# Order of the 32x32 block products in the delta stage of a decoder kernel: tile by tile instead of the four diagonal tiles in turn

## What was changed

The two loops of `block_products` change places. The products, their operands, their PSUM places and the increments are the same; eight products in a row now use the same diagonal tile of the array, where before each product used the next tile.

```diff
             def block_products(bank, left, right, done):
 
-                for m in range(NT * NH // 2):
-                    for n in range(NU):
-                        r = slice(BLK * n, BLK * (n + 1))
+                for n in range(NU):
+                    r = slice(BLK * n, BLK * (n + 1))
+                    for m in range(NT * NH // 2):
                         mm = nc.tensor.matmul(bank[r, m, :], left[r, m, :], right[r, m, :], start=True, stop=True, skip_group_check=True)
                         if m == NT * NH // 2 - 1:
                             mm.then_inc(done, 1)
```

## The program it belongs to

```python
def _delta_rule(q, k, v, beta, c=32):
    q = _l2norm(q); k = _l2norm(k)
    v = v * beta[..., None]
    kb = k * beta[..., None]
    ...                                   # split into n = L // c chunks
    attn = -(kb @ jnp.swapaxes(k, -1, -2)) * strict_low
    def row_body(i, a):
        upd = jnp.einsum('...k,...kj->...j', a[..., i, :], a)
        return a.at[..., i, :].add(jnp.where(col < i, upd, 0.0))
    attn_inv = jax.lax.fori_loop(1, c, row_body, attn) + jnp.eye(c)
    u = attn_inv @ v
    w = attn_inv @ kb
    def step(S, xs):
        q_i, k_i, u_i, w_i = xs
        attn_loc = jnp.einsum('bhid,bhjd->bhij', q_i, k_i) * incl_low
        u_i = u_i - w_i @ S
        o_i = q_i @ S + attn_loc @ u_i
        return (S + jnp.swapaxes(k_i, -1, -2) @ u_i, o_i)
    ...
```

## Where the time went without the edit

| | value |
|---|---|
| time, median of three runs | 1488.09 us |
| the profiled execution: its own time, span | 1495.01 us, 1493.2 us |
| TensorE (PE) busy, weight loads (PEld) busy | 1083.5 us (73%), 684.3 us (46%) |
| VectorE, ScalarE, GpSimd busy | 713.5 us, 526.2 us, 169.5 us |
| mean granted TensorE clock | 0.833 of full speed |
| L300 matmuls into bkB (2048 records) | 35.3 us busy, 28.8 us idle before them, "issue" |
| L300 matmuls into bkC and bkD (2048 records) | 38.3 us busy |

### Its profile

The page is one execution under the profiler, slowest core; times in us unless marked ns, Lnnn a source line. Parts: engine busy times, 40 slices in busy tenths (PEclk is TensorE's granted clock), DMA queues, the critical chain, the costliest instruction groups (busy, mean ns, idle before and its releaser), DMA issues. The chain is left out here.

```text
span 1493.2 us, 28452 instructions
## 1 busy us (share of the span) xinstructions
PE 1083.5 (73%) x12238; PEld 684.3 (46%) x12238; DVE 713.5 (48%) x1703; ACT 526.2 (35%) x786; POOL 169.5 (11%) x130
## 2 busy tenths in 40 slices
PE   4787777777375965966867465345687799999997
PEld 2455544443254855756657333123455543333332
DVE  2457667886843142152142226654467744334243
ACT  1355666656221021021211122322365553333332
POOL 1111111100212030030030111211011000000000
PEclk9999999998695885776877756556699989999999
DMA  5523232220030000000030310611132000000000
GB/s 153 106 65 65 59 68 60 60 44 2 7 120 4 8 15 4 7 15 3 22 51 2 103 32 29 139 44 22 32 67 65 2 1 0 1 7 7 0 8 7
DMA packets 42304, 56.30 MB, mean 38 GB/s; under 512 B 3386, under 2 KB 38971, under 8 KB 39363
## 3 DMA queue, kind: packets, MB, share of 16 engines
q1 hardware_dynamic: 42178, 54.48, 15.7%
HBM read 39.79 MB, written 14.68 MB: 36 GB/s over the span
## 5 line engine op out<-in xcount | busy, mean ns | idle before, releaser
L869 DVE TENSOR_REDUCE mx<-bkA 128x4 f32<-128x512 f32 (+1 forms) x192 | 200.5, 1044 | 125.4 <-PE bkA L798 89.0
L1029 ACT ACTIVATE wide<-bkB 128x1024 f32<-128x1024 f32 x192 | 163.0, 880 | 102.6 <-PE bkB L835 70.9
L2119 ACT ACTIVATE pair<-bkB,MW 128x512 f32<-128x512 f32 x128 | 86.8, 687 | 166.9 <-PE bkB L2005 139.1
L2075 DVE TENSOR_TENSOR pair<-pair,bkA 128x1024 f32<-128x1024 f32 x64 | 77.6, 1219 | 126.7 <-PE bkA L2013 126.7
L2005 PE MATMUL bkB<-XT,MW 128*128 128x512 f32 x256 | 126.8, 617 | 0.0
L2025 PE MATMUL bkC<-pair,MW 128*128 128x512 f32 x256 | 121.4, 597 | 5.9 <-DVE pair L2075 5.9
L2025 PEld LDWEIGHTS bkC<-pair,MW 128*128 128x128 f32 x256 | 46.5, 189 | 64.6 <-issue 44.0
L822 PE MATMUL bkB<-nmT,sel 64*128 64x256 bf16 (+1 forms) x768 | 73.1, 270 | 0.3 <-ACT nmT L1021 0.3
L2005 PEld LDWEIGHTS bkB<-XT,MW 128*128 128x128 f32 x256 | 43.2, 188 | 45.8 <-issue 45.8
L790 PE MATMUL bkA<-ops 48*128 48x256 bf16 (+1 forms) x384 | 38.2, 282 | 32.0 <-DVE mx L869 26.8
L702 PE MATMUL bkD<-W,wide 128*128 128x128 f32 x16 | 4.5, 434 | 74.1 <-DVE wide L1604 74.1
(11 more groups left out here) (328 smaller groups left out, 2025.0 us busy)
## 6 DMA issues: line engine op xcount, KB each, us to landing
stack_scratch<-ups SPq DMA_DIRECT2D x24, 384.0 KB, 2.5
ops<-stack_scratch SPq DMA_DIRECT2D x84, 64.0 KB
pair<-stack_scratch SPq DMA_DIRECT2D x84, 64.0 KB
ops<-in_taps SPq DMA_DIRECT2D x2, 2048.0 KB, 11.2
MW<-in_MW SPq DMA_DIRECT2D x4, 1024.0 KB, 17.3
ops<-stack_scratch SPq DMA_DIRECT2D x12, 192.0 KB
pair<-stack_scratch SPq DMA_DIRECT2D x12, 192.0 KB
W<-in_W SPq DMA_DIRECT2D x1, 2179.0 KB, 8.8
```

What stands on the lines that cost most here:

```text
L869: nc.vector.tensor_reduce(mx[:, b, qt, :, 2 * u:2 * u + 2], bkA[:, :, 0:2 * kw].rearrange("q a (h k) -> q a h k", h=2), AX.X, ALU.max).the ...
L1029: nc.scalar.activation(pT[:, n % 2, kt, :, 0:wd], bkB[:, kt, :, 0:wd], ACT.Exp, scale=SCALE).then_inc(sem("A.exp"), 1)
L2075: nc.vector.tensor_tensor(hT[:, n % 2, :, :], hr[:, n % 2, :, :], bkA[:, n % 2, :].rearrange("p (o t) -> p o t", o=1).to_broadcast([P, HID ...
L2119: nc.scalar.activation(hr[:, n % 2, f, :], bkB[:, n % 2, f, :], ACT.Relu, bias=mw("eb1")[:, 2 * (n % NE) + f:2 * (n % NE) + f + 1]).then_i ...
```

## Timing with the edit

The kernel now needs 3.5% more time.

The changed kernel takes 1545.34 us (median of 4 runs, 1539.66 to 1554.99) against 1491.28 us for the kernel before (4 runs, 1487.3 to 1505.68). The ratio of the times is 1.0351, 95% interval [1.0258, 1.0444]: slower by about 54 us.

The account below looks back on a forecast made before the run. The prediction took TensorE alone to bound the four delta stretches before L300. Their 64 batches, each losing 1.6 us after stalls absorb part, add 102 us, all on the path, giving 1590 us, range 1496 to 1630.

Parts of the forecast that it names:

- The time on one tile: In the four delta stretches before L300, a record of 32 columns on one tile takes 53 ns at 1.2 GHz.
- No overlap once a tile has a row of eight: In the delta stretches, eight products in a row use one tile without overlap; a batch takes 3.4 us instead of 1.82.
- The weight loads stay hidden: In the delta stretches, weight loads add no time; if not hidden on one tile, the kernel takes above 1620 us.
- Stalls for instructions absorb a part: TensorE's instruction stalls in the delta stretches absorb part of each batch's loss: 1.6 us instead of 2.5 us.
- the forecast case: The delta stretches run at a granted clock of 0.50, 1.2 GHz, and the kernel takes 1590 us.
- its rival: TensorE without pauses gets 2.4 GHz in the delta stretches, 27 ns a record: 1492 us; within 2% had chance 0.23.

## Review

### Why the prediction was right in direction and range, and what it mis-sized

**The main cause.** Float32 products of 32x32 on one diagonal tile of the array are bound by streaming their 32 columns: at the 1.2 GHz granted in these stretches a record starts every 53.3 ns on one tile, two records to a product. Before, four tiles worked at once and records came every 13.3 ns, in bursts with waits for instructions between them; eight products in a row on a tile take most of that concurrency away. A batch of 64 records rose from 1.79 to 2.69 us, the four stretches from 114.4 to 172.1 us, and the kernel's median by 54 us. With two tiles in turn the kernel was as fast as with four (ratio 1.0033 [0.9982, 1.0085]). With 64 columns streamed per load on one tile, records came 106.7 ns apart and the kernel took 1710 us, so it is the stream that binds and not the load.

The Trainium skill's TensorEngine Tiling (Array Packing), Key Properties, says that different tiles can load weights and multiply in parallel. The trace agrees: 13.3 ns a record on four tiles, 53.3 ns on one.

**The time on one tile: right.** The prediction took 211 ns for 128 columns at the same clock and read 53 ns for 32. The trace shows 53.3 ns.

**No overlap once a tile has a row of eight: wrong, and this is the mis-sized term.** The prediction gave a batch 64 x 53 ns = 3.4 us, +1.6 us, and +102 us in all. The batch took 2.69 us, +0.90 us, and 64 of them +57.7 us. The next tile's train starts when the old one has three of its 16 records left to start, so a train has a period of 667 ns instead of 16 x 53.3 = 853 ns; the 256 trains save 48 us between them. That this leaves just the 54 us of the medians is in part luck: the stretches lost 57.7 us, because they had taken 114.4 us and not the 116 us reckoned from one of them, and because the last train of each is not overlapped; outside them the profiled executions differ by 11 us the other way. With four products in a row the trains of eight started every 240 ns instead of 427, again with three records left, and the kernel lost only 0.7%. The overlap is a fixed few records: it weighs more the shorter the run on one tile.

**The weight loads stay hidden: right at 1.2 GHz.** With 64 columns in place of 32 for each load the pace of one tile was 106.7 ns in place of 53.3, so the load adds nothing. The prediction's own ground for it, 113 ns for records with 128-column weights as "about the load alone", is not shown by that row, which times no load by itself.

**Stalls for instructions absorb a part: right.** Before, TensorE's matmuls waited 50.7 us at L300 for instructions; after, only the four waits ahead of the stretches are left. Every one of the 29 stalls inside the stretches of the kernel before ended 1.2 to 1.6 us after a 16384-byte packet of instructions had landed. Had the change met a train without stalls (0.85 us a batch), it would have cost 1.8 us a batch and not 0.9. But the prediction read the line "issue 129.3 us, 62 times" as stalls of the engine alone. That line adds the weight-load queue to the matmul queue, and holds 23.8 us that the first loads of the four stretches waited and that have nothing to do with the supply.

**The clock: the forecast case held, and its rival did not.** The fear was that a TensorE without pauses is granted 2.4 GHz and makes up the loss. It was busy in every one of 38 us and stayed at 0.50. Started at full clock by dense full-array products put ahead of the stretch, it fell to 0.50 within about 5 us in each of the four stretches, again while busy without a break. The rival's pace at full clock, 27 ns a record, was near: at 2.4 GHz a batch took 1.63 us, 25 ns a record, which is under the 28 ns at which instructions came. The Trainium skill's TensorE: Matmul & The Clock Gate, "What's actually happening", ties the clock to how busy TensorE has been recently. This trace does not agree if busy is the profile's busy time: that was 100% at 0.50. What in a train of 32x32 products fails to hold the clock, their rows and columns or the share of the array they use, was not separated by any run; with 64 columns for each load the clock was 0.50 as well.

**Left open.** Why the look-ahead ends at three records, and why one tile's pace at 2.4 GHz is 31.7 ns and not half of 53.3, was measured and not explained. A diagonal tile of the array goes with its own 32 partitions of operands and output in every run, so "on one tile" cannot be told apart here from "on the same 32 partitions".

### What to carry to other kernels

Small products that sit on different tiles of the array should be issued so that neighbours in program order use different tiles: rotating over two was enough here, and over four gave nothing more, because instructions arrived only every 28 ns a record. Before costing a change of order, find the second limit (stalls marked "issue" between bursts), since it hides a slowdown up to its own pace and a speed-up beyond it. Where a run on one tile can't be avoided, a short one costs little: eight records in a row cost 0.7% of this kernel, sixteen cost 3.5%.

### What the runs showed of the hardware that was not expected

- A new tile's train starts with three records of the old tile left to start, for trains of 8 and of 16 records and for 32 and 64 columns alike.
- TensorE busy for 38 us without a pause on 32x32 tiles was granted 1.2 GHz throughout, and lost 2.4 GHz within about 5 us of starting such work at it.
- At 2.4 GHz records of one tile came 31.7 ns apart, at 1.2 GHz 53.3 ns: the full clock is worth a factor 1.68 there, and not 2.
- Weight loads for the tile that is streaming cost nothing at 1.2 GHz: 53.3 ns for 32 columns and 106.7 ns for 64 leave no fixed part.
- Instructions come in packets of 16384 bytes. In the kernel before they landed 3.9 us apart in a stretch with no other transfer, and every 127 records TensorE stood still until 1.2 to 1.6 us after a landing.
